# The eight-bit feed-forward stage rewritten, and the wave stage's tables and matrices made within it

**Profiler page.** The page is one execution under the profiler, slowest core; times in us unless marked ns, Lnnn a source line. Parts: engine busy times, 40 slices in busy tenths (PEclk is TensorE's granted clock), DMA queues, the critical chain, the costliest instruction groups (busy, mean ns, idle before and its releaser), DMA issues. The chain is left out here.

```text
span 3102.1 us, 51792 instructions
## 1 busy us (share of the span) xinstructions
PE 2486.7 (80%) x16334; PEld 1843.2 (59%) x16335; DVE 2155.0 (69%) x4380; ACT 1552.9 (50%) x4327; POOL 972.6 (31%) x1308
## 2 busy tenths in 40 slices
PE   4888888866959999899435896999997689878385
PEld 3666666656946666566214774666664466656374
DVE  5999999961337777667686154888885489967344
ACT  6677777632227777655221143777774244444011
POOL 3454868644520000033104011111110133324553
PEclk8899999978979999999766697999998899998698
DMA  9300000006720000000000300000000000000356
GB/s 347 161 1 1 9 6 9 6 14 195 214 78 2 0 0 0 5 2 0 8 0 15 52 1 17 1 0 0 0 1 8 17 1 0 0 9 23 104 161 189
DMA packets 85404, 128.60 MB, mean 41 GB/s; under 512 B 30393, under 2 KB 53761, under 8 KB 81154
## 3 DMA queue, kind: packets, MB, share of 16 engines
q1 hardware_dynamic: 76034, 107.66, 11.1%
q0 software_dynamic: 9216, 19.02, 1.7%
HBM read 69.23 MB, written 57.41 MB: 41 GB/s over the span
## 5 line engine op out<-in xcount | busy, mean ns | idle before, releaser
L871 DVE TENSOR_TENSOR_SCAN s_state<-s_decay,s_state 128x4096 f32<-128x4096 f32 x32 | 278.0, 8688 | 1.6
L1717 ACT ACTIVATE s5a_prob<-s5a_scoreP,s5a_nmax 128x256 f32<-128x256 f32 x512 | 235.6, 475 | 67.8 <-DVE s5a_nmax L1891 66.8
L760 PE MATMUL s_ysumP<-s_state,ident 128*128 128x256 f32 x1024 | 258.3, 401 | 0.0
L608 ACT ACTIVATE s_decay<-s_delta,s_aneg 128x255 f32<-128x255 f32 x512 | 211.8, 495 | 51.7 <-POOL s_delta L438 51.5
L1717 ACT ACTIVATE s2s_prob<-s2s_scoreP,s2s_nmax 128x128 f32<-128x128 f32 (+1 forms) x512 | 208.7, 424 | 44.9 <-DVE s2s_nmax L1889 43.6
L760 PEld LDWEIGHTS s_ysumP<-s_state,ident 128*128 128x128 f32 x1024 | 203.2, 205 | 29.4
L3379 POOL DMA_INDIRECT parts<-m_y,m_to x160 | 153.6, 960 | 158.5 <-DVE m_y L3470 124.5
L1891 DVE TENSOR_REDUCE s5a_nmax<-s5a_scoreP 128x4 f32<-128x1024 f32 x128 | 156.7, 1224 | 46.1 <-PE s5a_scoreP L1812 42.3
L668 PE MATMUL s_bcP<-s_bc,s_sel 96*128 96x256 bf16 x768 | 133.3, 313 | 65.2 <-DVE s_state L881 45.6
L1889 DVE TENSOR_REDUCE s2s_nmax<-s2s_scoreP 128x2 f32<-128x256 f32 (+1 forms) x256 | 130.6, 552 | 63.3 <-PE s2s_scoreP L1807 59.4
L881 DVE TENSOR_TENSOR s_state<-s_state,s_bcP 128x1024 f32<-128x1024 f32 x128 | 149.8, 1217 | 21.8 <-PE s_bcP L668 20.0
(11 more groups left out here) (643 smaller groups left out, 6188.2 us busy)
## 6 DMA issues: line engine op xcount, KB each, us to landing
sorted<-blank SPq DMA_DIRECT2D x32, 1105.0 KB, 27.9
m_w<-in_m_w SPq DMA_DIRECT2D x120, 256.0 KB
m_xin<-sorted SPq DMA_DIRECT2D x80, 130.0 KB
m_back<-parts SPq DMA_DIRECT2D x32, 256.0 KB, 5.5
m_w<-in_m_w SPq DMA_DIRECT2D x40, 128.0 KB
s_mats<-s_scratch SPq DMA_DIRECT2D x4, 1024.0 KB, 13.3
parts<-m_y,m_to POOLq DMA_INDIRECT x160
out<-xres SPq DMA_DIRECT2D x8, 256.0 KB, 5.6
```

What stands on the lines that cost most here:

```text
L608: ins = nc.scalar.activation(decay[c][:, n, 1:], delta[:, c, 1:], ACT.Exp, scale=aneg[:, c, n:n + 1])
L760: ins = nc.tensor.matmul(ysumP[:, c, :], ident[:], state[s][:, c, n, :], start=False, stop=(n == NS - 1))
L871: nc.vector.tensor_tensor_scan(cells, flat(decay[c]), cells, 0.0, ALU.mult, ALU.add).then_inc(S["scanned"], 1)
L1717: ins = nc.scalar.activation(prob[i][:, h, a:b], scoreP[i][:, h, a:b], ACT.Exp, bias=nmax[:, p % 4, h, r:r + 1], accum_out=den[s][:, r, 2 ...
```

**Starting point.**

| | before |
|---|---|
| median of three runs | 3100.62 us (3095.09 to 3104.61) |
| the profiled execution's own time | 3103.86 us |
| its span in the profile | 3102.1 us |
| PE busy | 2486.7 us (80%) |
| DVE busy | 2155.0 us (69%) |
| ACT busy | 1552.9 us (50%) |
| POOL busy | 972.6 us (31%) |
| mean granted TensorE clock | 0.888 of full speed |
| stage 3, last residual add of stage 2 to its own last | 1511.3 to 1661.2 us |
| wave stage, until the first product with `mats` | 1661.2 to 1726.7 us |

**Task.**

```python
def ffn(x, clip_x, clip_down, w_gate, w_up, w_down):      # x: 4096 tokens x 128, layer-normed
    xq = act_fake_quant(x, clip_x)                        # scale = sigmoid(clip) * max|x| / 127, over ALL of x
    h = silu(xq @ weight_fake_quant(w_gate).T) * (xq @ weight_fake_quant(w_up).T)      # 352 wide
    return act_fake_quant(h, clip_down) @ weight_fake_quant(w_down).T                  # max|h| over ALL of h
x = x + ffn(layernorm(x), ...)

def wave(x, ...):                                         # K = 64 channels, chunks of 64 tokens
    mag_pow = sigmoid(log_decay)[:, None] ** arange(64)
    kr, ki = mag_pow * cos(frequency * arange(64)), mag_pow * sin(frequency * arange(64))
    L_r, L_i = kr[:, j - s], ki[:, j - s]                 # lower triangular, from the weights alone
    beta = layernorm(x) @ w_in.T
    c = recurrence over the chunks of beta with L_r, L_i  # complex
    x1 = x + sigmoid(layernorm(x) @ w_gate.T + b_gate) * (coupling(c) @ w_out.T)
    return x1 + silu(layernorm(x1) @ w_mlp1.T + b1) @ w_mlp2.T + b2
x = x + wave(layernorm(x), ...)
```

**Patch.** Stage 3: statistics of the norm are taken eight tiles at a time ahead of the wait for the weights; GpSimd also makes a shift and ScalarE applies the norm. The maximum of `xn` is taken in four pieces, `xn` is quantised in four pieces into a buffer for all tiles, and transposes run one turn ahead of the gate/up products. The maximum of `hid` is taken turn by turn. In the last pass ScalarE does the final step of the rounding, and DVE quantises turn t+1 before it adds turn t. All loops are unrolled. The making of `mats` moves from stage 4 into stage 3: loads, powers, angles (behind the second maximum), sine, tables (behind the second turn of the last pass) and the DMAs. Their buffers and semaphores live in an outer scope around both stages.

```diff
 # stage 3, sync: behind the weights' loads
+load_all(sp, w.wave_loaded, [(w.ld[:], dram["s4_ld"]), (w.fr[:], dram["s4_fr"])])
+sp.wait_ge(w.table_ready, 1)
+sp.dma_start(w.scratch.rearrange("q k i -> k q i"), w.table[:]).then_inc(w.table_out, 16)
+sp.wait_ge(w.table_out, 16)
+for part_in in range(2): for part_out in range(2): sp.dma_start(w.mats[...], src).then_inc(w.mats_ready, 16)
 # stage 3, gpsimd
-norm.setup(pool)
-for t in turns(pool, N): norm.root(nc, pool, t)
+for q in range(NQ):
+    pool.wait_ge(S["means"], 2 * q + 2)
+    nc.gpsimd.tensor_tensor(rstd[:, mine], var[:, mine], power[:], ALU.pow)
+    nc.gpsimd.tensor_tensor(shift[:, mine], nmean[:, mine], rstd[:, mine], ALU.mult)
+# behind the first all-reduce: w.magp in four parts, ALU.pow
 # stage 3, scalar
+for q in range(NQ):
+    for i in range(q * Q, q * Q + Q):
+        nc.scalar.activation(xn[:, i, :], xres[:, i, :], ACT.Identity, bias=shift[:, i:i + 1], scale=rstd[:, i:i + 1])
-for t, s in pairs(ac): ... xqT                            # all transposes, then all silus
-for t in turns(ac, N): ... silu
+turn_in(0)
+for t in range(N):
+    if t + 1 < N: turn_in(t + 1)
+    ... silu
+nc.scalar.activation(w.trig[:], w.ang[:], ACT.Sin)
+for t in range(N):
+    for c, m in enumerate(MC):
+        nc.scalar.activation(hq[t % 2][0:m, c, :], cols(hid[0:m, c, :], t), ACT.Copy, bias=-ROUND)
 # stage 3, vector
+for q in range(NQ): bn_stats x8, bn_aggr x8, var, nmean    # ahead of ve.wait_ge(S["loaded"], ...)
-for t in turns(ve, N): norm.rows(...)
-nc.vector.tensor_reduce(xmax[:], xn[:], XY, ALU.max, apply_absolute_value=True)
+for q in range(NQ): nc.vector.tensor_reduce(xmaxs[:, q:q + 1], rows(xn, q, Q), XY, ALU.max, ...)
-tensor_scalar(xn[:], ...) twice over all of xn, then xqs[s] turn by turn behind S["turned"]
+for q in range(N // 2): tensor_scalar(rows(xn, q, 8)) twice, then xq for two turns, no wait
 for t in range(N):
     ... hid[c] = upP[c] * scale * silu[c]
-hmaxs over hid[0:m, c, :] (4096 wide) x3 behind the loop
+    if t: sizes(t - 1)                                     # three maxima, 512 wide
+angles()
-for t: mult/min x3, max/add x3, -ROUND to hq x3, wait out, y, xres
+quant(0)
+for t in range(N):
+    if t + 1 < N: quant(t + 1)                             # mult/min x3, max/add x3
+    add(t)                                                 # wait out, y, xres
+    if t == 1: tables()
 # stage 4: the same loads, powers(t), angles(), sine, tables() and DMAs taken out
-pe.wait_ge(S["mats_ready"], 64)
+pe.wait_ge(waves.mats_ready, 64)
```

More of the change, by code:

```diff
@@ L2457, in layout3, with __init__, stage3 @@
             "s3_clip": np.concatenate([i["L0_ffn_clip_x"], i["L0_ffn_clip_down"]]).reshape(1, 2)}
-def stage3(nc, xres, ident, dram):
+class Waves:
+    def __init__(self, nc, sc):
+        K = self.K = 64
+        self.ld = sc.sb("ld", [K, 1])
+        self.fr = sc.sb("fr", [K, 1])
+        self.power = sc.sb("power", [K, K])
+        self.magn = sc.sb("magn", [K, 1])
+        self.magp = sc.sb("magp", [K, K])
+        self.phase = sc.sb("phase", [K, K])
+        self.turn = sc.sb("turn", [K, 2, K])
+        self.ang = sc.sb("ang", [K, 2, K])
+        self.trig = sc.sb("trig", [K, 2, K])
+        self.table = sc.sb("table", [K, 3, 2 * K])
+        self.mats = sc.sb("mats", [P, K, 2, K])
+        self.scratch = nc.dram_tensor("s4_scratch", (3, K, 2 * K), F32, kind="Internal").ap()
+        self.wave_loaded = sc.sem("wave_loaded")
+        self.powers = sc.sem("powers")
+        self.zeroed = sc.sem("zeroed")
+        self.mag_ready = sc.sem("mag_ready")
+        self.magp_ready = sc.sem("magp_ready")
+        self.ang_ready = sc.sem("ang_ready")
+        self.trig_ready = sc.sem("trig_ready")
+        self.table_ready = sc.sem("table_ready")
+        self.table_out = sc.sem("table_out")
+        self.mats_ready = sc.sem("mats_ready")
+def stage3(nc, xres, ident, dram, w):
     I = 352
@@ L2467, in stage3 @@
     N = NT // G
+    Q = 8
+    NQ = NT // Q
     W = G * P
@@ L2470, in stage3 @@
     ROUND = 1.5 * 2.0 ** 23
+    K = w.K
+    TWO_PI = 2.0 * math.pi
+    PI1 = 201.0 / 32
+    PI2 = 2029.0 / 2 ** 20
+    PI3 = TWO_PI - PI1 - PI2
     with ExitStack() as ctx:
@@ L2487, in stage3 @@
         wdrow = sc.sb("wdrow", [P, C])
-        norm = Norm(sc, "n_", G)
+        stat = sc.sb("stat", [P, NT, 8])
+        var = sc.sb("var", [P, NT])
+        nmean = sc.sb("nmean", [P, NT])
+        power = sc.sb("power", [P, Q])
+        rstd = sc.sb("rstd", [P, NT])
+        shift = sc.sb("shift", [P, NT])
+        cell = sc.sb("cell", [P, 2])
         xn = sc.sb("xn", [P, NT, C])
-        xq = sc.sb("xq", [P, 2 * G, C], BF16)
+        xq = sc.sb("xq", [P, NT, C], BF16)
         xqT = sc.sb("xqT", [P, NT * P], BF16)
+        xmaxs = sc.sb("xmaxs", [P, NQ])
         xmax = sc.sb("xmax", [P, 1])
@@ L2509, in stage3 @@
                  "xq_ready", "turned", "xqT_ready", "diag_ready", "wdrow_turned", "wdrow_ready", "gate", "up", "silu_ready",
-                 "hid_ready", "hmax_ready", "hall_ready", "hq_ready", "out", "out_used", "id16", "y_ready")
+                 "hid_ready", "hmax_ready", "hall_ready", "hq_ready", "out", "out_used", "id16", "flattened", "means", "rstd_ready", "shifts", "xn_ready", "quant", "y_ready", "x_ready")
         S = {n: sc.sem(n) for n in names}
         block = ctx.enter_context(nc.Block())
[L2514 to L2517, removed]
         def rows(buf, t, n=G):
[L2520 to L2524, removed]
+            return buf[:, n * t:n * t + n, :]
         def cols(ap, t):
-            return ap[..., t * W:t * W + W] if isinstance(t, int) else ap[..., bass.ds(t * W, W)]
-        xqs = [xq[:, s * G:s * G + G, :] for s in range(2)]
+            return ap[..., t * W:t * W + W]
         LOADS = 6
@@ L2540, in _ @@
                       (wd[:], dram["s3_wd"]), (clip[:], dram["s3_clip"].to_broadcast([P, 2]))])
+            load_all(sp, w.wave_loaded, [(w.ld[:], dram["s4_ld"]), (w.fr[:], dram["s4_fr"])])
+            sp.wait_ge(w.table_ready, 1)
+            sp.dma_start(w.scratch.rearrange("q k i -> k q i"), w.table[:]).then_inc(w.table_out, 16)
+            sp.wait_ge(w.table_out, 16)
+            for part_in in range(2):
+                for part_out in range(2):
+                    q = (0, 1)[part_out] if part_in == 0 else (2, 0)[part_out]
+                    src = bass.AP(tensor=w.scratch.tensor, offset=q * K * 2 * K, ap=[[1, K], [2 * K, K], [1, K]])
+                    sp.dma_start(w.mats[part_in * K:part_in * K + K, :, part_out, :], src).then_inc(w.mats_ready, 16)
         @block.gpsimd
@@ L2546, in _ @@
             pool.memset(ones[:], 1.0).then_inc(S["filled"], 1)
-            norm.setup(pool)
-            for t in turns(pool, N):
-                norm.root(nc, pool, t)
+            pool.memset(cell[:], 0.0).then_inc(S["flattened"], 1)
+            pool.memset(power[:], -0.5).then_inc(S["flattened"], 1)
+            pool.memset(hmaxs[:], 0.0).then_inc(S["flattened"], 1)
+            pool.iota(w.power[:], pattern=[[1, K]], base=0, channel_multiplier=0,
+                      allow_small_or_imprecise_dtypes=True).then_inc(w.powers, 1)
+            pool.memset(w.table[:], 0.0).then_inc(w.zeroed, 1)
+            pool.wait_ge(S["flattened"], 3)
+            for q in range(NQ):
+                mine = slice(q * Q, q * Q + Q)
+                pool.wait_ge(S["means"], 2 * q + 2)
+                nc.gpsimd.tensor_tensor(rstd[:, mine], var[:, mine], power[:], ALU.pow).then_inc(S["rstd_ready"], 1)
+                pool.wait_ge(S["rstd_ready"], q + 1)
+                nc.gpsimd.tensor_tensor(shift[:, mine], nmean[:, mine], rstd[:, mine], ALU.mult).then_inc(S["shifts"], 1)
             pool.wait_ge(S["xmax_ready"], 1)
             nc.gpsimd.partition_all_reduce(xall[:], xmax[:], P, bass.bass_isa.ReduceOp.max).then_inc(S["xall_ready"], 1)
+            pool.wait_ge(w.powers, 1)
+            pool.wait_ge(w.mag_ready, 1)
+            for part in range(4):
+                here = slice(16 * part, 16 * part + 16)
+                nc.gpsimd.tensor_tensor(w.magp[:, here], w.magn[:].to_broadcast([K, 16]), w.power[:, here], ALU.pow
+                                        ).then_inc(w.magp_ready, 1)
             pool.wait_ge(S["hmax_ready"], 1)
@@ L2568, in _, with turn_in @@
             nc.scalar.activation(wdrow[:], upP[:, 0, 0:C], ACT.Copy).then_inc(S["wdrow_ready"], 1)
-            for t, s in pairs(ac):
+            def turn_in(t):
                 ac.wait_ge(S["turned"], t + 1)
-                nc.scalar.activation(cols(xqT[:], t), turnP[s][:, 0:W], ACT.Copy).then_inc(S["xqT_ready"], 1)
-            for t in turns(ac, N):
+                nc.scalar.activation(cols(xqT[:], t), turnP[t % 2][:, 0:W], ACT.Copy).then_inc(S["xqT_ready"], 1)
+            turn_in(0)
+            for t in range(N):
+                if t + 1 < N:
+                    turn_in(t + 1)
                 for c, m in enumerate(MC):
@@ L2577, in _ @@
```

(125 more changed lines are left out.)

52 lines of the change are left out of this document (8 added, 44 removed).

**Forecast.** Bound: the chain of stages 3 and 4 between barriers, in stage 3 almost all DVE. Savings 24 + 5 - 1.5 - 2.5 + 18 + 19.5 - 1 = 61.5 us gave 3039 us; likeliest 3040, range 3026 to 3058 us.

**Effect.**

| | before | after |
|---|---|---|
| median time, four runs each | 3097.86 us (3092.00 to 3104.61) | 3010.13 us (3007.13 to 3023.88) |
| the profiled execution, its span | 3103.86, 3102.1 us | 3007.13, 3005.4 us |
| stage 3 (last product of stage 2 to first warm-up product) | 152.1 us | 100.7 us |
| wave stage, front (warm-up products to first product with `mats`) | 64.4 us | 49.3 us |
| wave stage, recurrence (first to last of its product groups) | 37.5 us | 19.7 us |

The two spans differ by 96.7 us: 51.4 in stage 3, 36.5 in the wave stage, 7.6 behind it and 1.2 ahead of it.

What follows compares the result with a forecast made beforehand.

Steps and rivals of the forecast that it cites:

- Stages 3 and 4 stand between barriers, so a saving reaches the end: Premise for both stages: time saved in their chain shortens the whole kernel by the same amount; total saving 61.5 us.
- Stage 3, forecast 43 us: Chain almost all DVE: front gains 24 us, middle 5 less 1.5 and 2.5, last pass 18.
- The middle: Stage 3: earlier products and no 3.7 us bubble gain about 5 us; maxima cost 1.5, angles 2.5.
- The last pass: End of stage 3: turns fall from 6.9 to about 4.0 us, the pass from 55 to 37, gaining 18.
- Wave stage up to the recurrence: PE starts after warm-up products at 1672.8, eight turns at 4 us: 19.5 us gained, less 1 us for a barrier.
- The recurrence and what follows: Wave stage from the first product with mats onward: the sum gave it no saving of its own.
- The busier stretch lowers the clock.: Rival, wave stage and behind: lower TensorE clock costs 16 and 29 us, fetching 20; ends at 3104 us; held unlikely, slower 0.01.

**Why the prediction was wrong.**

The forecast was 3040 us, in a range of 3026 to 3058, from 3100.62; measured were 3010.13 us. It was added up from a saving of 61.5 us; between the two traces it was 96.7 us. The difference is 8.4 us more in stage 3, 3.4 us less ahead of the recurrence, 21.4 us in and behind the recurrence, where nothing was forecast, and 8.8 us outside the two stages.

**Stages 3 and 4 stand between barriers, so a saving reaches the end.** Right: 87.9 of the 96.7 us between the two traces lie in these two stages. 7.6 us lie behind them and were not pursued; the longest of all remainders is that of the trace before (1217.0 us, in seven others 1206 to 1213).

**Stage 3, forecast 43 us, measured 51.4.** The mechanisms were right and the sizes too small (each counted from the end of stage 2). Statistics in the load wait and the norm on ScalarE were to give 24 us up to the first scale and gave 26.4. The middle was to give 1 us net and gave 2.6. The last pass, with one rounding step on ScalarE and DVE a turn ahead of PE, was to take turns of 4.0 us and 37 us in all; a turn took 3.64 us and the pass 32.9, so it gave 22.2 us and not 18. DVE was the bound there, as forecast: ScalarE's 1.67 us and PE's 1.46 us a turn fit under it.

**Wave stage up to the recurrence, forecast 18.5 us with the barrier, measured 15.1.** PE was to start its turns where the warm-up products end and to take 4 us for each of eight. (From 1672.8 us that makes 1704.8 and not the 1707 of the forecast.) At full clock a turn took 3.66 us, at half clock 6.8. PE got its first tile 1.45 us after the warm-up products and stopped for another 3.18 us for the second, because DVE waited 7.41 us for GpSimd; the clock fell at that stop, and the first turn behind it ran at 0.50. GpSimd's first arithmetic came 7.10 us behind its last memset, the last 5.6 us of them with its input ready. With one idle multiply put behind the all-reduce of stage 3, the gap went to that multiply (6.73 us) and the front took 42.6 us instead of 49.3. The gap stands in the trace before as well, as 7.0 us ahead of the iota, with DVE waiting 5.57 us for it; the forecast took no account of it.

**The recurrence and what follows, forecast unchanged, measured 21.4 us shorter (17.8 + 3.6).** This is the step that failed most. The sum ended where PE reaches the recurrence: it counted the 7.2 us stop for the matrices as 7.2 us and took the products behind it at their old duration. But those products ran at a granted clock of 0.50, while the products ahead of the stop had run at 0.98. A stop of 7.8 us put into the new kernel ahead of the recurrence took the clock from 1.00 to 0.50 and the recurrence from 19.7 to 37.5 us; with the same hold, but PE kept at work on idle products, the clock stayed at 1.00 and the recurrence took 19.6 us. In the old kernel with idle products ahead of the recurrence it took 19.5 us too, so where and when the matrices are made does not matter to it (the matrices were there in time in that trace, so it says nothing on the stop). So the stop for the tables' DMA cost its own length and the half clock behind it. The trace before had it already: 16 products of the recurrence in 3.65 us (2.01 after), while 8 gate products took 1.16 us a little earlier and 2.08 us where the clock was at 0.50.

**"The busier stretch lowers the clock."** As a way to end slower than before it did not come; as a risk it was real. In a second trace of the new kernel, 3048.18 us long, the clock fell not in a busy stretch but at the same 3.2 us stop of PE, and then stayed at 0.50 for 106 us, through the front (70.5 us), the recurrence (37.5) and beyond. Eight executions of the new kernel took 3004 to 3048 us, with mean clocks from 0.907 to 0.891; four of them are at 3018 us or above, and their median is 3014. The first four took at most 3023.88 us, which was luck: the second four have a median of 3031 us, inside the forecast range. In that execution of 3048 us the gain is 50 us, nearly all of it stage 3. The 20 us that this rival gave to fetching the unrolled instructions show in no run: stage 3, all unrolled, took 100.7 to 100.9 us in all five traces of the whole rewrite.

The main cause of the 88 us: the rewrite of stage 3 takes 51 us off a chain that is almost all DVE (152.1 to 100.7 us; 51 us of the median with the rewrite alone), and making the matrices early takes 34 to 38 us more by the medians. In the trace of 3007 us about 21 of these come from the TensorE clock that stays up in the recurrence. They did not come where the clock was down: between the trace of 3048 us and one of the rewrite alone, both at 0.50 in front and recurrence, the move of the matrices gained nothing (330.1 and 330.2 us for the two stages together).

Not settled: why the clock returned after 8 us in one execution and not within 106 us in another, with the same products and PE fully busy. Nor why keeping PE at work through an 8 us hold gave 3043 us in three of four runs, while its one trace, of the fourth, was 13 us shorter. With the 3.2 us stop removed, all four executions took 3008 us or less, while four of the eight with it took 3018 us or more. That points to the stop, but only one of those four executions has a trace, and it does not prove that the long half clock never comes without it.

**What to carry to other kernels.**

Price a stop of PE as the stop plus what the products behind it cost at the clock that they are granted; compare the duration of one product form on both sides of the stop before calling what follows unchanged. In a chain between barriers, work that needs no activations belongs into an earlier stage whose engine or DMA queues idle, and the gain is to be looked for past the wait that it removes. When a stop is filled as a test, read in the trace that the stop was there to be filled. Where times of one kernel spread by over a per cent, take several traces and read the clock of each stretch before crediting an edit with the difference.

**What the runs showed of the hardware.**

- The TensorE clock can stay at half speed with PE fully busy: 0.50 from 1629 to 1735 us, with PE busy in all of the first 90 us, in an execution whose twin had 1.00 from 1633 us on. The Trainium skill, "TensorE: Matmul & The Clock Gate", section "What's actually happening", says that the throttled state is the default and that activity releases it. The traces agree where the clock fell from 1.00 to 0.50 across a hold that left PE idle for 7.8 us and stayed at 1.00 through the same hold filled with products; they do not for the 90 us. The same page, section "Seeing it yourself", warns of a clock seen stuck, at another ratio, for over 50 us.
- How long the clock stays down after a stop differs from one execution to the next. Behind the stop of 3.2 us in the front of the wave stage it was back at 1.00 about 8 us later in one trace of the new kernel, and still at 0.50 after 106 us in another; in a variant with the same front it stayed at 0.50 from 1630 to 1667 us, with PE busy throughout.
- GpSimd's first arithmetic or iota behind a cross-partition all-reduce came 6.7 to 7.6 us behind the instruction ahead of it, with no instruction in between in the trace: 7.0 us before the change, 7.1 us twice after it, 6.7 us at the multiply that was put there for it, 7.6 us the longest of all traces. In the wave stage of the new kernel the input came 1.45 us into the gap, and the gap was no longer for it. Memsets in between were not held up. The Trainium skill, "GPSIMD Engine Reference", section "Instruction dispatch", tells of about 6 us for the first call to a freshly loaded kernel, with no visible instruction. The size here is a little above that; that an all-reduce makes GpSimd load code again was not measured by itself.
